# Attention: q and k squared by one activation per tile, their sums taken by the vector engine

## The chip, the cores and the metric

The kernel runs on one core of a Trainium2 chip. The core has five engines with an instruction queue each: TensorE (PE, with its weight loads PEld), VectorE (DVE), ScalarE (ACT), GpSimd (POOL) and SyncE (SP, which only issues transfers here). They wait for each other through semaphores. The metric is the device time of one execution in microseconds; lower is better.

## The reference

One transformer layer on x of shape (4, 1024, 512): a layer norm, attention with 16 heads of 128, and a mixture of experts. The change touches the attention, which is (shortened):

```python
q = (x @ wq).reshape(b, s, H, DK)
q = _rmsnorm(q, q_norm_w)
latent = x @ w_kv_down
v = latent @ wv
k_rope, k_nope = latent @ w_k_rope, latent @ w_k_nope
q = concat(_apply_rope(q[..., :DR]), q[..., DR:])
k = concat(_apply_rope(k_rope), k_nope)
k = _rmsnorm(k, k_norm_w)
scores = einsum(q, k) / sqrt(DK), masked causally
out = softmax(scores) @ v
return out @ wo
```

where `_rmsnorm(x, w)` is `x * rsqrt(mean(x * x) + 1e-6) * w`. The sums of squares in these two norms, of q and of k over 128 numbers each, are what the change computes in another way.

## The kernel before

The program prepares split weights, runs the attention of four batches, and then the mixture of experts. The attention of a batch opens with the layer norm and a projection to the latent (128 wide). Then it goes through 8 rounds, one for each pair of heads. Matrix products are made in three parts, of a high and a low part of each operand, so results go from PSUM through a "high" activation on ScalarE and a "low" subtraction on VectorE.

A round has two kinds of steps. A head step u makes tile u of q and k, 128 rows by 512 columns (two heads of q, two of k), for u from 0 to 7, and carries the transposes three tiles behind, up to u = 10. A softmax step u makes one 128-row block of scores of one head, for u from 0 to 15, with the products behind it up to u = 22. The order is written out by `plan`: head steps 0 to 6 of the next round stand between softmax steps 16 to 22 of this one, and head steps 7 to 10 before softmax steps 0 to 2. Where a batch opens, head steps 0 to 6 stand alone. Every engine runs the same order in its own queue, strictly in sequence. So there are 28 heads inside the loops (7 in each of 4 batches) and 4 that open a batch.

For a tile the engines do this (lines of the profile; L43 to L45 are the three parts of any product, L410 is any high part, L491 any low part):
- PE projects into the tile at_slot (15 products of 256 columns, L43 to L45), and later transposes the scaled tile into at_turn (L706).
- ACT squares the four quarters of the tile, each with an accumulator output into at_sums (L439), and behind it makes the high parts of the transposed tile three back (L447, L410).
- POOL adds epsilon (L397) and raises to the power of -1/2 (L402), into at_rstd.
- DVE multiplies q by its norm weights (L558), makes the low parts three tiles back (L566, L568), adds an output product to the accumulator in the steps that have one (L615), then scales k with at_rstd (L535) and rotates both (L544 twice, L549, L551). L535 and the rotation of tile u stand in head step u + 1, ahead of L558 of tile u + 1.

The first softmax step then takes row maxima (L578) and the shift (L581) on DVE, the exponential on ACT (L462), and the normalisation on DVE (L592). PE's transposes of a tile wait for the rotation and for the low parts two transposes back; its output product waits until the one before has been added (L615).

The squares of a tile and what waits for them:

```python
for k in range(4):
    last = nc.scalar.activation(squares[:, k, :], banks("qk", u)[:, k * DK:(k + 1) * DK],
                                ACT.Square, accum_out=sums[:, u, k:k + 1])
last.then_inc(summed, 1)
```

Of the kernel before, what the change touches and what calls it, by code (L numbers as in the profile page):

```python
# [6 lines left out]
ALU = mybir.AluOpType  # L7
ACT = mybir.ActivationFunctionType
AXIS_X = mybir.AxisListType.X
# [14 lines left out]
TB = S // P  # L24
# [119 lines left out]
def attention(nc, x, w_kv_down, q_norm_rows, k_norm_col, cos, sin, w_hi_dram, w_lo_dram, x2_dram):  # L144
# [56 lines left out]
    with ExitStack() as ctx:  # L201
# [6 lines left out]
        def sem(name):  # L208
            return ctx.enter_context(nc.semaphore(name))
# [69 lines left out]
        turn_hi, turn_lo = sem("at_turn_hi"), sem("at_turn_lo")  # L279
        lat_hi_done, lat_lo_done, lat_copied = (  # L280
            sem("at_lat_hi_done"), sem("at_lat_lo_done"), sem("at_lat_copied"))
        summed, eps_added, rstd_ready = sem("at_summed"), sem("at_eps_added"), sem("at_rstd_ready")
        q_scaled, kr_scaled, rope_parts, rope_done = (
            sem("at_q_scaled"), sem("at_kr_scaled"), sem("at_rope_parts"), sem("at_rope_done"))
        max_ready, shift_ready, exp_done, inv_ready, probs_ready = (
# [33 lines left out]
        def banks(kind, n):  # L319


            at = use(kind, n)
            if at < 2 * TB:
                return slot[:, at // 2 % 2, at % 2 * BANK:(at % 2 + 1) * BANK]
            return slot[:, n % 2, :]
# [81 lines left out]
        @block.scalar  # L407
        def _(act):
            def high(dst, src, signal, **more):
                nc.scalar.activation(dst, src, ACT.Copy, **more).then_inc(signal, 1)  # L410

            act.wait_ge(consts_loaded, 16 * 5)
            high(down_hi[:], down_raw[:], down_hi_done)
            act.wait_ge(k_scaled, 2)
            with act.Fori(0, B) as b:
                for t in range(TB):
                    act.wait_ge(turn_filled, batch_turns(b) + t + 1)
                    high(xT_hi[:, :, t * P:(t + 1) * P], turn[:, t % 2], turn_hi)
                for n in range(2):
                    act.wait_ge(slot_filled, batch_ring(b) + n + 1)  # L420
                    high(latT_hi[:, n * BANK:(n + 1) * BANK], slot[:, n, 0:BANK], lat_hi_done)
                for n in range(2):
                    act.wait_ge(slot_filled, batch_ring(b) + 2 + n + 1)
                    high(lat_hi[:, n * GT:(n + 1) * GT, :].rearrange("p t d -> p (t d)"), slot[:, n, 0:BANK],
                         lat_hi_done)
                act.wait_ge(x_loaded, 16 * b + 16)
                act.wait_ge(x2_stored, 16 * b)
                nc.scalar.activation(acc[:], x_in[:], ACT.Copy).then_inc(x_copied, 1)


                def step(kind, u, r, ring0, turns0):
                    if kind == "head":
                        if u < TB:
                            act.wait_ge(slot_filled, ring0 + use("qk", u) + 1)
                            if u == 0:
                                act.wait_ge(eps_added, r * TB)
                            act.wait_ge(summed, r * TB + u)
                            for k in range(4):
                                last = nc.scalar.activation(squares[:, k, :],  # L439
                                                            banks("qk", u)[:, k * DK:(k + 1) * DK],  # L440
                                                            ACT.Square, accum_out=sums[:, u, k:k + 1])
                            last.then_inc(summed, 1)
                        if u >= 3:
                            n = u - 3
                            w = turns["qkT", n]
                            act.wait_ge(turn_filled, turns0 + w + 1)
                            nc.scalar.activation(qkT_hi[:, 0:2, n * P:(n + 1) * P], turn[:, w % 2, 0:2, :],  # L447
                                                 ACT.Copy)
                            high(qkT_hi[:, 2:4, n * P:(n + 1) * P], turn[:, w % 2, 2:4, :], turn_hi,
                                 scale=k_scale[:, 0:1])  # L450
                        return

                    def exponentials():
                        if u >= STEPS:
                            return
                        _, h, t = step_of(u)
                        width = (t + 1) * P
                        act.wait_ge(shift_ready, r * STEPS + u + 1)
                        if u >= 3:
                            before = turns["probsT", u - 3, len(chunks(step_of(u - 3)[2])) - 1]  # L460
                            act.wait_ge(turn_filled, turns0 + before + 1)
                        nc.scalar.activation(probs[:, u % 3, 0:width], banks("scores", u)[:, 0:width],  # L462
                                             ACT.Exp, bias=shift[:, u % 2:u % 2 + 1], scale=rstd[:, t, h:h + 1],
                                             accum_out=row_sum[:, u % 2:u % 2 + 1]).then_inc(exp_done, 1)

                    def value_highs():
                        if u - SPLIT_LAG in pv_steps:
                            n = pv_steps.index(u - SPLIT_LAG)
                            act.wait_ge(pv_filled, r * GROUPS + n + 1)
                            high(oT_hi[:, n % 4, :], pv[:], oT_hi_done)  # L470

                    def probs_highs():
                        if 2 <= u < STEPS + 2:
                            _, h, t = step_of(u - 2)
                            j = (u - 2) % GQ
                            for c, blocks in enumerate(chunks(t)):
                                w = turns["probsT", u - 2, c]
                                act.wait_ge(turn_filled, turns0 + w + 1)
                                high(pT_hi[:, h, blocks[0]:blocks[-1] + 1, j * P:(j + 1) * P],
                                     turn[:, w % 2, 0:len(blocks), :], turn_hi)  # L480

                    probs_highs()
                    exponentials()
                    value_highs()

                rounds(act, b, step)

        @block.vector
        def _(dve):
# [9 lines left out]
            with dve.Fori(0, B) as b:  # L499
# [29 lines left out]
                def step(kind, u, r, ring0, turns0):  # L529
                    if kind == "head":  # L530
# [21 lines left out]
                                                    ALU.subtract).then_inc(rope_done, 1)  # L552
                        if u < TB:
                            tile = banks("qk", u)[:, 0:4 * DK].rearrange("p (h d) -> p h d", h=4)
                            dve.wait_ge(summed, r * TB + u + 1)
                            if u >= 4:
                                dve.wait_ge(turn_filled, turns0 + turns["qkT", u - 4] + 1)
                            nc.vector.tensor_tensor(qk[:, u % 4, 0:2, :], tile[:, 0:2, :],  # L558
                                                    q_norm[:].unsqueeze(1).to_broadcast([P, 2, DK]), ALU.mult) \
                                .then_inc(q_scaled, 1)  # L560
# [1197 lines left out]
```

## Time and profile before

| | |
|---|---|
| median of three runs | 4298.47 us (4294.73 to 4306.0) |
| the profiled execution | 4295.95 us |
| its span, first to last instruction | 4293.8 us |
| mean granted TensorE clock | 0.904 |
| busy: PE, DVE, ACT, POOL | 3455.5, 2772.3, 1794.7, 1104.8 us |

The attention takes the stretch from about 109 to 2822 us of the span. Busy shares are means over stretches with different limits, so a round is read from its timeline: each row there is one instruction with its start, its duration, its engine and line, and in brackets how long the engine had stood idle before it and what ended that. A wait for two things is put down to the later one.

### The profile page before, as it was taken

Reading aid. Unit: us, or ns where it says so; the run is one execution under the profiler, and the core shown is the slowest. Engines: PE = TensorE matmul, PEld = TensorE weight load, DVE = VectorE, ACT = ScalarE, POOL = GpSimd, SP = SyncE. Lnnn points to the kernel's source line nnn. Section 1 sums busy time; section 2 is a strip of 40 time slices with the busy share of each in tenths; the row PEclk is TensorE's granted clock in tenths of the full one; section 3 lists DMA queues with packets and bytes.
Section 4 is the critical chain, followed back from the end, with each engine's and each line's share of the span. In section 5 each row is a group of like instructions: output and inputs, shape, how many; then the busy total and the mean of one; then the engine's idle time right before and its main releaser. Section 6 shows DMA issues by size and latency. Waiting matters only on the chain. (4 is left out here: it accounts for less than half of the span.)

```text
span 4293.8 us, 75392 instructions
## 1 busy us (share of the span) xinstructions
PE 3455.5 (80%) x21030; PEld 2976.0 (69%) x21031; DVE 2772.3 (65%) x6878; ACT 1794.7 (42%) x5403; POOL 1104.8 (26%) x1668
## 2 busy tenths in 40 slices
PE   2798888798888789988788898858886999999900
PEld 1687877688787678878677787746665777777700
DVE  3678778677877678777767877745553444444544
ACT  3455555455555455555455555523322333333200
POOL 1110110111011010111011011023336556665176
PEclk6899999899999889999889999979988999999955
DMA  7101010101001110010201001034334545544277
GB/s 292 40 25 42 22 44 30 55 23 36 30 22 51 43 35 22 22 44 22 72 13 44 22 22 44 10 102 73 59 49 136 178 174 176 187 171 157 86 240 226
DMA packets 111034, 337.33 MB, mean 79 GB/s; under 512 B 16816, under 2 KB 17200, under 8 KB 105680
## 3 DMA queue, kind: packets, MB, share of 16 engines
q1 hardware_dynamic: 51472, 191.12, 14.2%
q0 software_dynamic: 31808, 94.60, 7.1%
q10 hardware_dynamic: 27648, 50.34, 3.1%
q8 instruction: 49, 0.80, 0.1%
q14 instruction: 57, 0.47, 0.0%
HBM read 241.04 MB, written 94.96 MB: 78 GB/s over the span
## 5 line engine op out<-in xcount | busy, mean ns | idle before, releaser
L397 POOL TENSOR_TENSOR at_sums_eps<-at_sums,at_att_eps 128x4 f32<-128x4 f32 x256 | 54.1, 211 | 2058.8 <-ACT at_squares L439 2058.8
L462 ACT ACTIVATE at_probs<-at_slot,at_shift,at_rstd 128x128 f32<-128x128 f32 (+7 forms) x512 | 426.3, 833 | 279.7 <-DVE at_shift L581 274.0
L410 ACT ACTIVATE at_pT_hi<-at_turn 128x512 fp32r<-128x512 f32 (+3 forms) x768 | 350.4, 494 | 417.3 <-PE at_turn L753 415.4
L753 PE MATMUL at_turn<-at_ident,at_probs 128*128 128x128 f32 x2304 | 370.0, 288 | 161.3 <-DVE at_probs L592 155.1
L439 ACT ACTIVATE at_squares<-at_slot 128x128 f32<-128x128 f32 x1024 | 268.9, 277 | 482.2 <-PE at_slot L45 482.2
L491 DVE TENSOR_TENSOR at_pT_lo<-at_turn,at_pT_hi 128x512 fp32r<-128x512 f32 (+3 forms) x768 | 401.5, 551 | 52.2 <-ACT at_pT_hi L410 47.3
L578 DVE TENSOR_REDUCE at_row_max<-at_slot 128x1 f32<-128x128 f32 (+7 forms) x512 | 383.0, 748 | 9.9 <-PE at_slot L685 9.5
L753 PEld LDWEIGHTS at_turn<-at_ident,at_probs 128*128 128x128 f32 x2304 | 257.0, 145 | 190.5 <-issue 166.4
L43 PE MATMUL at_pv<-at_pT_hi,at_lat_hi 128*128 128x256 f32 (+1 forms) x1280 | 367.7, 287 | 3.3 <-DVE at_oT_lo L491 3.0
L44 PE MATMUL at_pv<-at_pT_lo,at_lat_hi 128*128 128x256 f32 (+1 forms) x1280 | 362.1, 283 | 0.0
L45 PE MATMUL at_pv<-at_pT_hi,at_lat_lo 128*128 128x256 f32 (+1 forms) x1280 | 360.8, 282 | 0.0
L43 PE MATMUL at_slot<-at_wqk_hi,at_xT_hi 128*128 128x256 f32 x1024 | 303.7, 297 | 60.2 <-ACT at_probs L462 53.9
L43 PE MATMUL at_slot<-at_qkT_hi 128*128 128x512 f32 (+3 forms) x768 | 316.4, 412 | 0.0
L45 PE MATMUL at_slot<-at_wqk_hi,at_xT_lo 128*128 128x256 f32 x1024 | 291.9, 285 | 0.0
L44 PE MATMUL at_slot<-at_wqk_lo,at_xT_hi 128*128 128x256 f32 x1024 | 291.6, 285 | 0.0
L44 PE MATMUL at_slot<-at_qkT_lo,at_qkT_hi 128*128 128x512 f32 (+3 forms) x768 | 283.7, 369 | 0.0
L45 PE MATMUL at_slot<-at_qkT_hi,at_qkT_lo 128*128 128x512 f32 (+3 forms) x768 | 280.6, 365 | 0.0
L592 DVE TENSOR_SCALAR at_probs<-at_probs,at_row_inv 128x128 f32<-128x128 f32 (+7 forms) x512 | 266.3, 520 | 18.2
L558 DVE TENSOR_TENSOR at_qk<-at_slot,at_q_norm 128x256 f32<-128x256 f32 x256 | 107.7, 421 | 253.9 <-ACT at_squares L439 253.5
L1366 POOL TENSOR_TENSOR ex_w_lo<-ex_w_raw,ex_w_hi x31 | 211.2, 6812 | 225.5 <-ACT ex_w_hi L1421 225.5
L43 PE MATMUL ex_gate_up<-ex_w_hi,ex_rowsT_hi 128*128 x640 | 265.5, 415 | 0.0
L402 POOL TENSOR_TENSOR at_rstd<-at_sums_eps,at_minus_half 128x4 f32<-128x4 f32 x256 | 259.3, 1013 | 22.9 <-POOL at_sums_eps L397 1.3
(267 smaller groups left out, 9883.8 us busy)
## 6 DMA issues: line engine op xcount, KB each, us to landing
ex_w_raw<-in_w SPq DMA_DIRECT2D x32, 1536.0 KB, 7.8
scratch_y<-ex_y ACTq DMA_DIRECT2D x160, 256.0 KB, 2.3
at_wqk_hi<-scratch_w_hi SPq DMA_DIRECT2D x32, 640.0 KB, 3.9
at_wqk_lo<-scratch_w_lo SPq DMA_DIRECT2D x32, 640.0 KB, 5.1
at_wvo_hi<-scratch_w_hi SPq DMA_DIRECT2D x32, 512.0 KB, 3.6
at_wvo_lo<-scratch_w_lo SPq DMA_DIRECT2D x32, 512.0 KB, 4.4
pw_raw<-in_attn_w SPq DMA_DIRECT2D x8, 1280.0 KB, 7.9
at_x_in<-in_x SPq DMA_DIRECT2D x4, 2048.0 KB, 11.2
```

Of the source, the lines that this page charges most:

```text
L43: pe.matmul(out, a, b, start=start, stop=False)
L44: pe.matmul(out, a, b_rest, start=False, stop=False)
L45: last = pe.matmul(out, a_rest, b, start=False, stop=stop)
L402: nc.gpsimd.tensor_tensor(rstd[:, i, :], sums_eps[:, i, :], minus_half[:, 0:4], ALU.pow).then_inc(rstd_ready, 1)
L410: nc.scalar.activation(dst, src, ACT.Copy, **more).then_inc(signal, 1)
L439: last = nc.scalar.activation(squares[:, k, :], banks("qk", u)[:, k * DK:(k + 1) * DK], ACT.Square, accum_out=sums[:, u, k:k + 1])
L462: nc.scalar.activation(probs[:, u % 3, 0:width], banks("scores", u)[:, 0:width], ACT.Exp, bias=shift[:, u % 2:u % 2 + 1], scale=rstd[:, t, ...
L491: nc.vector.tensor_tensor(dst, src, high, ALU.subtract).then_inc(signal, 1)
L578: nc.vector.tensor_reduce(row_max[:, one], banks("scores", u)[:, 0:width], AXIS_X, ALU.max).then_inc(max_ready, 1)
L592: nc.vector.tensor_scalar(probs[:, n % 3, 0:width], probs[:, n % 3, 0:width], row_inv[:, one], None, ALU.mult).then_inc(probs_ready, 1)
L753: last = nc.tensor.transpose(turn[:, w % 2, k - blocks[0], :], probs[:, (u - 2) % 3, k * P:(k + 1) * P], ident[:])
L1366: nc.gpsimd.tensor_tensor(w_lo[:, slot, :], w_raw[:, slot, :], w_hi[:, slot, :], ALU.subtract).then_inc(w_lo_done, 1)
```

## The change

The four accumulating activations of a tile become one activation over its 512 columns, without an accumulator. A new operation of the vector engine then sums the squares over each 128 columns into at_sums. The semaphore `summed`, which POOL waits for, is now raised by that sum, and a new one, `squared`, by the activation. ScalarE waits before a tile's squares until the tile before has been summed, as before by the same semaphore; now VectorE raises it.

```diff
-        summed, eps_added, rstd_ready = sem("at_summed"), sem("at_eps_added"), sem("at_rstd_ready")
+        squared, summed, eps_added, rstd_ready = (
+            sem("at_squared"), sem("at_summed"), sem("at_eps_added"), sem("at_rstd_ready"))
...
                             act.wait_ge(slot_filled, ring0 + use("qk", u) + 1)
-                            if u == 0:
-                                act.wait_ge(eps_added, r * TB)
                             act.wait_ge(summed, r * TB + u)
-                            for k in range(4):
-                                last = nc.scalar.activation(squares[:, k, :],
-                                                            banks("qk", u)[:, k * DK:(k + 1) * DK],
-                                                            ACT.Square, accum_out=sums[:, u, k:k + 1])
-                            last.then_inc(summed, 1)
+                            nc.scalar.activation(squares[:], banks("qk", u)[:, 0:4 * DK]
+                                                 .rearrange("p (h d) -> p h d", h=4), ACT.Square) \
+                                .then_inc(squared, 1)
...
-                            dve.wait_ge(summed, r * TB + u + 1)
+                            if u == 0:
+                                dve.wait_ge(eps_added, r * TB)
+                            dve.wait_ge(squared, r * TB + u + 1)
+                            nc.vector.tensor_reduce(sums[:, u, :], squares[:], AXIS_X, ALU.add) \
+                                .then_inc(summed, 1)
```

In the queue of DVE, this is tile 4 of a head inside the loop, from the scaling of q (L558) to the end of the rotation; before:

```order
L558 TENSOR_TENSOR at_qk<-at_slot,at_q_norm 128x256 [waits at_turn_filled,at_summed]
L565 REGISTER_ALU
L566 TENSOR_TENSOR at_qkT_lo<-at_turn,at_qkT_hi 128x2x128 [waits at_turn_hi]
L568 SCALAR_TENSOR_TENSOR at_qkT_lo<-at_turn,at_k_scale,at_qkT_hi 128x2x128
L535 TENSOR_TENSOR at_qk<-at_slot,at_rstd 128x256 [waits at_rstd_ready]
L544 TENSOR_TENSOR at_turned<-at_qk,at_cos 128x128 [waits at_kr_scaled,at_q_scaled]
```

and in the changed kernel, whose line numbers differ by a few:

```order
L555 TENSOR_REDUCE at_sums<-at_squares 128x4 [waits at_squared]
L559 TENSOR_TENSOR at_qk<-at_slot,at_q_norm 128x256 [waits at_turn_filled]
L566 REGISTER_ALU
L567 TENSOR_TENSOR at_qkT_lo<-at_turn,at_qkT_hi 128x2x128 [waits at_turn_hi]
L569 SCALAR_TENSOR_TENSOR at_qkT_lo<-at_turn,at_k_scale,at_qkT_hi 128x2x128
L532 TENSOR_TENSOR at_qk<-at_slot,at_rstd 128x256 [waits at_rstd_ready]
L541 TENSOR_TENSOR at_turned<-at_qk,at_cos 128x128 [waits at_kr_scaled,at_q_scaled]
```

The sum stands ahead of the scaling of q, and the wait for ScalarE has moved to it; the scaling of k, three rows further, waits for POOL, which waits for the sum.

In the queue of ACT, the squares of tile 5 in the same head, before:

```order
L439 ACTIVATE at_squares,at_sums<-at_slot 128x128 [waits at_summed]
L439 ACTIVATE at_squares,at_sums<-at_slot 128x128 x3
L446 REGISTER_ALU
L447 ACTIVATE at_qkT_hi<-at_turn 128x2x128 [waits at_turn_filled]
L410 ACTIVATE at_qkT_hi<-at_turn,at_k_scale 128x2x128
```

and in the changed kernel:

```order
L437 ACTIVATE at_squares<-at_slot 128x512 [waits at_summed]
L443 REGISTER_ALU
L444 ACTIVATE at_qkT_hi<-at_turn 128x2x128 [waits at_turn_filled]
L411 ACTIVATE at_qkT_hi<-at_turn,at_k_scale 128x2x128
```

One row stands for four; the high parts follow it as before.

## Rows read from the trace of the kernel before

**Rows 1.** Busy time by stretch, one round: stretch, its length, each engine, granted clock, DMA

```profile
1052.00:1056.00 4.00, 4.00 (x37) 4.00 (x36) 1.28 (x5) 0.19 (x2) 0.29 (x1) 1.00 0.00 0
...
1060.00:1064.00 4.00, 4.00 (x31) 3.72 (x29) 3.86 (x13) 1.88 (x11) 1.84 (x3) 1.00 0.00 0
...
1068.00:1072.00 4.00, 2.39 (x21) 2.07 (x19) 3.15 (x13) 2.21 (x12) 1.21 (x2) 1.00 0.80 271
...
1074.00:1076.00 2.00, 0.00 (x0) 0.00 (x0) 1.72 (x6) 0.54 (x2) 0.00 (x0) 0.72 0.82 341
```

The engines stand in the order PE, PEld, DVE, ACT, POOL, with the number of instructions in brackets.

**Rows 2.** List of waits: who, for whom, us in total, times, longest

```profile
DVE at_qk L558 <- ACT at_squares L439: 253.5, 116, 5.1
```

**Rows 3.** Timeline of ACT, DVE and POOL, hand-overs at tiles 2 and 3

```profile
1051.00 0.20 POOL L397 TENSOR_TENSOR at_sums_eps<-at_sums,at_att_eps 128x4 f32<-128x4 f32 x1 [2.76 <-ACT at_squares L439]
...
1051.28 1.01 POOL L402 TENSOR_TENSOR at_rstd<-at_sums_eps,at_minus_half 128x4 f32<-128x4 f32 x1
...
1052.32 0.42 DVE L535 TENSOR_TENSOR at_qk<-at_slot,at_rstd 128x256 f32<-128x256 f32 x1 [0.34 <-POOL at_rstd L402]
...
1055.81 0.28 ACT L439 ACTIVATE at_squares<-at_slot 128x128 f32<-128x128 f32 x1 [4.88 <-PE at_slot L45]
...
1056.98 0.42 DVE L558 TENSOR_TENSOR at_qk<-at_slot,at_q_norm 128x256 f32<-128x256 f32 x1 [3.25 <-ACT at_squares L439]
...
1057.03 0.20 POOL L397 TENSOR_TENSOR at_sums_eps<-at_sums,at_att_eps 128x4 f32<-128x4 f32 x1 [4.74 <-ACT at_squares L439]
```

**Rows 4.** Timeline of DVE, tiles 3 to 7 of one head

```profile
1058.69 0.41 DVE L535 TENSOR_TENSOR at_qk<-at_slot,at_rstd 128x256 f32<-128x256 f32 x1
...
1060.01 0.42 DVE L558 TENSOR_TENSOR at_qk<-at_slot,at_q_norm 128x256 f32<-128x256 f32 x1
...
1061.07 0.41 DVE L535 TENSOR_TENSOR at_qk<-at_slot,at_rstd 128x256 f32<-128x256 f32 x1
...
1063.48 0.68 DVE L615 TENSOR_TENSOR at_acc<-at_out_ps,at_acc 128x512 f32<-128x512 f32 x1
1064.08 0.41 DVE L535 TENSOR_TENSOR at_qk<-at_slot,at_rstd 128x256 f32<-128x256 f32 x1
...
1067.10 0.41 DVE L535 TENSOR_TENSOR at_qk<-at_slot,at_rstd 128x256 f32<-128x256 f32 x1
...
1069.13 0.42 DVE L558 TENSOR_TENSOR at_qk<-at_slot,at_q_norm 128x256 f32<-128x256 f32 x1 [0.63 <-ACT at_squares L439]
...
1070.34 0.42 DVE L535 TENSOR_TENSOR at_qk<-at_slot,at_rstd 128x256 f32<-128x256 f32 x1
```

**Rows 5.** Timeline of PE and DVE, end of the same head

```profile
1064.21 0.50 PE L43 MATMUL at_out_ps<-at_wvo_hi,at_oT_hi 128*128 128x512 f32 x1
...
1070.48 0.66 PE L706 MATMUL at_turn<-at_ident,at_qk 128*128 128x128 f32 x4 [1.10 <-DVE at_qkT_lo L568]
...
1072.39 0.28 DVE L578 TENSOR_REDUCE at_row_max<-at_slot 128x1 f32<-128x128 f32 x1
```

**Rows 6.** Groups by line and shape: busy us, mean ns | idle before, releasers

```profile
L439 ACT ACTIVATE at_squares<-at_slot 128x128 f32<-128x128 f32 x1024 | 268.9, 277 | 482.2 <-PE at_slot L45 482.2
L410 ACT ACTIVATE at_pT_hi<-at_turn 128x512 fp32r<-128x512 f32 x384 | 223.5, 602 | 350.3 <-PE at_turn L753 350.3
...
L592 DVE TENSOR_SCALAR at_probs<-at_probs,at_row_inv 128x512 f32<-128x512 f32 x64 | 31.1, 486 | 2.3
...
L1119 DVE TENSOR_REDUCE ft_entry_f<-ft_entry_hot 128x16 f32<-128x512 f32 x8 | 5.5, 686 | 0.3
```

**Rows 7.** Timeline of DVE and POOL, tile 4 of the same head

```profile
1059.20 0.29 DVE L544 TENSOR_TENSOR at_turned<-at_qk,at_cos 128x128 f32<-128x128 f32 x1
...
1059.26 0.29 POOL L397 TENSOR_TENSOR at_sums_eps<-at_sums,at_att_eps 128x4 f32<-128x4 f32 x1 [0.95 <-ACT at_squares L439]
```

**Rows 8.** Timeline of DVE, tiles 0 and 7 of a head that opens a batch

```profile
818.82 0.42 DVE L535 TENSOR_TENSOR at_qk<-at_slot,at_rstd 128x256 f32<-128x256 f32 x1 [1.11 <-POOL at_rstd L402]
...
834.04 0.41 DVE L535 TENSOR_TENSOR at_qk<-at_slot,at_rstd 128x256 f32<-128x256 f32 x1
```

## The prediction

> **What bounds the kernel now.** I began with the busy times by stretch of one round of the attention loop [rows 1]. From 1052 to 1056 us TensorE is busy for all 4.00 us and VectorE for 1.28; from 1060 to 1064 TensorE for 4.00 and VectorE for 3.86; from 1068 to 1072 TensorE for 2.39 and VectorE for 3.15. So the head of a round (the eight tiles of q and k of the next pair) begins bound by TensorE and ends bound by VectorE. ScalarE, which the change relieves, is busy for 0.19 to 2.21 of the 4 us in the same three.
>
> Next the list of waits [rows 2]: VectorE waits 253.5 us in total for the squares, 116 times. That is four times in each of 28 heads inside the loop (7 in each of 4 batches) and once in each of the 4 heads that open a batch. It looks like a prize, but most of it is TensorE's time: before tile 3, VectorE waits 3.25 us and ScalarE itself waited 4.88 us for TensorE [rows 3]; of VectorE's wait the squares are only the last 1.17 us (1055.81 to 1056.98).
>
> Then VectorE's own order in the last tiles [rows 4]. From the scaling of k (L535) of tile 3 at 1058.69 it takes 1.32 us to the scaling of q (L558) of tile 4 (the rotation lies between), and 1.06 us more to L535 of tile 4 (L558, then the low parts L566 and L568). A plain tile so costs 2.38 us, and one with an output added to the accumulator (L615) 3.01 or 3.02. There is no gap in it until tile 7, where VectorE waits 0.63 us. What follows the head waits for VectorE: TensorE's transposes for L568, 1.10 us, and the softmax begins with the first row maximum at 1072.39 [rows 5].
>
> **The change part by part.**
>
> *Off ScalarE.* Four activations and their accumulator reads now hold ScalarE for 1.14 us (release of VectorE at 1056.98, less 0.03 of hand-over, less the start at 1055.81). One activation over 512 columns is not in the trace with this function; a copy of 512 columns out of PSUM takes 602 ns and a square of 128 columns 277 [rows 6], so I take 0.60, as the copy has the size. ScalarE is relieved by 0.54 us a tile, 256 tiles, 138 us of work. By itself that is worth nothing where TensorE or VectorE sets the pace, and I cost it at nothing, except at tile 3.
>
> *Onto VectorE.* One sum of 128x512 into 128x4, from SBUF. The nearest row is the same operation on the same number of elements, 128x512 into 128x16: 686 ns; the lowest candidate is a pass of the same size in the scalar form, 486 ns [rows 6]. I take 0.69, as the first row is the same operation, and keep 0.49 for the range. The next VectorE instruction starts 0.08 us before such a one ends (L615 of 0.68 at 1063.48, then L535 at 1064.08, 0.60 later [rows 4]), so the sum costs VectorE 0.61 us. The Trainium skill, VectorE: DVE Perf Modes, section on the perf-mode tier table, gives a tensor_reduce only the plain rate and a tensor_scalar on fp32 in SBUF twice that; by it the longer of the two prices holds, and the sum below stays at 4393 instead of 4358. The two rows agree with that order.
>
> *The new chain.* Before, the sums were ready whenever ScalarE had finished, mostly long before VectorE came to the tile, so POOL's work on them (add epsilon, L397; power, L402) lay beside VectorE's rotation of the tile ahead. Now the sum itself is in VectorE's queue, behind that rotation, and L535 of the same tile needs POOL's result. From the end of the sum: POOL starts 0.08 later (0.03 of hand-over, and 0.05 that POOL trails VectorE at 1057.03 against 1056.98), its second instruction starts 0.28 after the first and takes 1.01 (1051.00, 1051.28), and L535 follows 0.03 later (1052.32) [rows 3]. Together 1.40, so L535 cannot start sooner than 0.69 + 1.40 = 2.09 us after the sum starts. VectorE has 0.61 + 1.06 = 1.67 us of its own work there, so it now idles 0.42. A plain tile becomes 2.09 + 1.32 = 3.41 us. With an L615 in the gap (0.60), VectorE's own 2.27 us covers POOL, and the tile becomes 2.27 + 1.32 = 3.59.
>
> POOL's price depends on what runs beside it. One L397 took 0.29 instead of 0.20, while L544 ran on VectorE [rows 7]. The Trainium skill, SBUF — State Buffer, section "Who interferes with whom", says that a VectorE instruction with two SBUF inputs contends with a GpSimd instruction reading SBUF, and one with at most one does not. L544 has two; L558, L566 and L568, which now run beside POOL, have one in PSUM, so by that rule the short durations hold (4393), and without it 0.09 more on each hand-over (4403).
>
> *The 28 heads in the loop.* Tiles 0 to 2 fall where TensorE is full and nothing of theirs is waited for. At tile 3 VectorE still waits for TensorE: squares from 1055.81 to 1056.41, sum from 1056.44, L535 at 1058.53, against 1058.69: 0.16 gained. Tile 4 takes 3.41 against 2.38 (+1.03); tiles 5 and 6, with an L615, 3.59 against 3.01 and 3.02 (+0.58, +0.57); tile 7 3.41 against 3.24 (+0.17, since its wait of 0.63 is swallowed) [rows 4]. Sum +2.19 us. The row maximum of [rows 5] stands behind tile 7 on VectorE, and from there on the softmax is a chain through VectorE and ScalarE, so all of it shifts: 28 x 2.19 = 61.3 us.
>
> *The 4 heads that open a batch.* There is no softmax beside them. L535 goes from 818.82 (tile 0) to 834.04 (tile 7): 15.22 us for seven tiles [rows 8]. They become 7 x 3.41 = 23.87 (+8.65), and tile 0's sums come 0.18 later (0.60 + 0.03 + 0.69 against 1.14). 4 x 8.83 = 35.3 us.
>
> *Waits moved.* ScalarE now waits for VectorE's sum of the tile before, as the squares have one buffer. That sum ends over 2 us ahead of the next one's start, and an activation needs 0.6, so what is queued behind it on ScalarE (high parts, exponentials) loses nothing that VectorE waits for. L615 of tile 5 moves from 1063.48 to about 1064.94, and TensorE's next output product, at 1064.21 [rows 5], waits for it: about 1.4 us, still before VectorE reaches tile 7. The weight loads issued by SP wait for the last L535 and move by 2 us, with most of a round in hand. Nothing outside attention changes.
>
> *Sum.* 61.3 + 35.3 = 96.6 us on the profiled execution's own 4295.95 us gives 4392.6, say 4393. That execution is 2.5 us under the median of the three runs (4298.47).
>
> **Rivals.**
>
> *ScalarE's relief counts (faster).* Place: tile 7, where VectorE waits 0.63 us for the squares at 1069.13 [rows 4]. If VectorE got there with the sums of tiles 4 to 6 hidden, 0.54 us would go in each of 28 heads, 15 us: 4281. It decides in favour only if VectorE arrives less than about 0.6 us late; by the working it arrives 2 us late. Against it stands that VectorE has no gap from tile 4 on.
>
> *The softmax absorbs the shift.* If the stretch after the row maximum has slack, the 61.3 us go and the batch openings' 35.3 stay: 4331. For it: VectorE is busy only 1.72 of 2 us from 1074 to 1076 [rows 1]. Against: its waits there are for ScalarE and TensorE instructions that waited for VectorE before.
>
> *TensorE becomes slow as well.* It loses its clock after standing still: the granted clock is 1.00 to 1072 and 0.72 from 1074 to 1076, where it does nothing [rows 1]. In the new head it would stand still for some 1.4 us at the output product and 2 us behind L568. If the clock fell to its lower level before tile 7, its projection would come about 1.4 us after VectorE is ready: 28 x 1.4 = 39 us more, 4432. Against: TensorE's 1.10 us gap at 1070.48 cost no clock.
>
> *No effect.* The instruction order of the changed kernel shows the new operations in place, so it does what it says; an effect near zero (4296) would need gains that no row shows.
>
> **How the numbers follow.** The forecast, with its bounds of 4358 (sum at 0.49) and 4403 (POOL stretched), has 0.77; the absorbed shift 0.08; the slow TensorE 0.07; the relief 0.04; no effect 0.04. The range of 4355 to 4425 holds the forecast with both bounds and reaches most of the way to the slow TensorE; what lies below it is at most 0.17. About 0.3% (13 us) can be told from no change: faster 0.04, same 0.06 (with a little of the absorbed shift), slower 0.90.
>
> **What the profile will show.** Right: the sum at about 690 ns, the activation at about 600; a POOL release of L535 in nearly every plain tile, some 0.4 us each, and over 1 us in a batch's tiles 1 and 2, where L566 and L568 are missing; L535 of neighbouring tiles 3.4 us apart at a batch opening; the round longer by 2.2 us with the same softmax stretch. Wrong: L535 waiting for nothing, TensorE waiting less than before at the transposes after tile 7, or a round that keeps its length although the first row maximum moved.

## The result and the profile after

The changed kernel takes 4419.31 us (median of four runs, 4417.65 to 4424.27), against 4299.99 for the kernel before beside it: 1.0265 times as long, 95% interval 1.0243 to 1.0287. The profiled execution took 4420.69 us, with a span of 4418.9 and a mean granted clock of 0.891 (before 0.904). So the kernel lost 119 us where 97 were forecast.

The groups by line and shape of the changed kernel, columns as in [rows 6]:

```profile
L437 ACT ACTIVATE at_squares<-at_slot 128x512 f32<-128x512 f32 x256 | 153.1, 598 | 688.7 <-PE at_slot L45 535.4 <-DVE at_sums L555 153.4
L555 DVE TENSOR_REDUCE at_sums<-at_squares 128x4 f32<-128x512 f32 x256 | 174.5, 682 | 185.9 <-ACT at_squares L437 185.9
L532 DVE TENSOR_TENSOR at_qk<-at_slot,at_rstd 128x256 f32<-128x256 f32 x256 | 107.8, 421 | 53.5 <-POOL at_rstd L403 53.1
```

The activation takes 598 ns and the sum 682, as taken from [rows 6]. The list of waits of the changed kernel, columns as in [rows 2]:

```profile
DVE at_sums L555 <- ACT at_squares L437: 185.9, 88, 4.5
ACT at_squares L437 <- DVE at_sums L555: 153.4, 80, 2.9
PE at_turn L707 <- DVE at_qkT_lo L569: 111.6, 77, 2.8
DVE at_qk L532 <- POOL at_rstd L403: 53.1, 116, 1.5
```

VectorE's wait for the squares fell from 253.5 us in 116 waits [rows 2] to 185.9 in 88: in each head inside the loop the one at tile 7 has gone. The waits for POOL went from 15.3 us in 34 to 53.1 in 116. ScalarE's 153.4 us are harmless: these 80 waits stand at tiles 5 and 6 of a head inside the loop and at tiles 2 to 7 of an opening, where VectorE never waits for the squares.

The timeline of DVE and POOL in tiles 4 to 7 of one head (the answer to [rows 4] and [rows 3]):

```profile
1113.72 0.42 DVE L532 TENSOR_TENSOR at_qk<-at_slot,at_rstd 128x256 f32<-128x256 f32 x1 [0.34 <-POOL at_rstd L403]
...
1117.30 0.42 DVE L532 TENSOR_TENSOR at_qk<-at_slot,at_rstd 128x256 f32<-128x256 f32 x1
...
1120.88 0.42 DVE L532 TENSOR_TENSOR at_qk<-at_slot,at_rstd 128x256 f32<-128x256 f32 x1
...
1122.20 0.68 DVE L555 TENSOR_REDUCE at_sums<-at_squares 128x4 f32<-128x512 f32 x1
1122.80 0.42 DVE L559 TENSOR_TENSOR at_qk<-at_slot,at_q_norm 128x256 f32<-128x256 f32 x1
1122.96 0.20 POOL L398 TENSOR_TENSOR at_sums_eps<-at_sums,at_att_eps 128x4 f32<-128x4 f32 x1 [2.28 <-DVE at_sums L555]
...
1123.24 1.01 POOL L403 TENSOR_TENSOR at_rstd<-at_sums_eps,at_minus_half 128x4 f32<-128x4 f32 x1
...
1124.28 0.42 DVE L532 TENSOR_TENSOR at_qk<-at_slot,at_rstd 128x256 f32<-128x256 f32 x1 [0.34 <-POOL at_rstd L403]
```

From the sum at 1122.20 to the scaling of k at 1124.28 are 2.08 us (forecast 2.09), with POOL's two instructions between and a gap of 0.34 on VectorE that POOL ends. Tiles 5 and 6, where an output is added in that gap, follow at 3.58 and 3.58 (forecast 3.59), tile 7 at 3.40 (3.41). At an opening neighbouring scalings stand 3.41 or 3.42 us apart (the answer to [rows 8]):

```profile
863.09 0.42 DVE L532 TENSOR_TENSOR at_qk<-at_slot,at_rstd 128x256 f32<-128x256 f32 x1 [0.34 <-POOL at_rstd L403]
...
866.50 0.42 DVE L532 TENSOR_TENSOR at_qk<-at_slot,at_rstd 128x256 f32<-128x256 f32 x1 [0.34 <-POOL at_rstd L403]
```

TensorE, end of the same head (the answer to [rows 5]):

```profile
1117.44 0.50 PE L43 MATMUL at_out_ps<-at_wvo_hi,at_oT_hi 128*128 128x512 f32 x1 [1.44 <-DVE at_acc L616]
...
1126.48 1.11 PE L707 MATMUL at_turn<-at_ident,at_qk 128*128 128x128 f32 x4 [1.47 <-DVE at_qkT_lo L569]
```

The output product waits 1.44 us, as worked out. The last transposes now take 1.11 us in place of 0.66: they run at the lower clock. That leads to what was not forecast. The attention, divided at starts of VectorE's rows and summed (us; a tile stands for its scaling of k, "stretch" is from a round's first row maximum to its last, "next" from there to the first scaling of k of the next head, the rest is what lies between these pieces, and the attention's end is taken at its last row maximum; the sums are of rows printed to 0.01 us and can be 0.1 off; forecasts from the prediction's terms):

| piece | before | after | difference | forecast |
|---|---|---|---|---|
| 28 heads, scaling of k, tile 0 to 3 | 416.7 | 412.4 | -4.3 | -4.5 |
| the same, tile 3 to 7 | 326.1 | 391.3 | +65.2 | +65.8 |
| 4 openings, tile 0 to 7 | 62.2 | 95.6 | +33.4 | +34.6 |
| softmax stretch, 32 | 1276.2 | 1292.4 | +16.2 | 0 |
| next, 28 | 290.0 | 304.7 | +14.7 | 0 |
| the rest | 406.7 | 403.4 | -3.3 | +0.7 |
| end of the attention | 2777.9 | 2899.8 | +121.9 | +96.6 |

The terms of the heads and the openings are there to within 1.2 us each, and 1.0 of that 1.2 is one opening of before, which took 16.27 us in place of the 15.2 in the forecast. Two pieces that were taken as unchanged bring 30.9 more. Both lie where TensorE's granted clock is down. Ahead of the next head, the first projection in before, and then in the changed kernel with the windows around it (columns as in [rows 1]):

```profile
1116.74 0.39 PE L43 MATMUL at_slot<-at_wqk_hi,at_xT_hi 128*128 128x256 f32 x1 [1.92 <-ACT at_probs L462]
```

```profile
1088.47 0.58 PE L43 MATMUL at_slot<-at_wqk_hi,at_xT_hi 128*128 128x256 f32 x1 [1.93 <-ACT at_probs L459]
```

```profile
1086.00:1088.00 2.00, 0.54 (x5) 0.30 (x3) 1.32 (x3) 1.86 (x3) 0.00 (x0) 1.00 0.00 0
1088.00:1090.00 2.00, 1.53 (x7) 1.53 (x8) 0.49 (x2) 0.69 (x3) 0.00 (x0) 0.61 0.00 0
1090.00:1092.00 2.00, 2.00 (x12) 2.00 (x12) 0.00 (x0) 0.00 (x0) 0.00 (x0) 0.54 0.00 0
1092.00:1094.00 2.00, 2.00 (x20) 2.00 (x18) 1.21 (x4) 1.47 (x3) 0.33 (x2) 1.00 0.00 0
```

The gap is the same 1.9 us in both; what differs is that the clock fell to its lower level (1.2 of 2.4 GHz) there. "Next" is 10.3 us in 26 of the 28 rounds of before and 11.5 to 11.8 in 12 of 28 of the changed kernel.

At the start of the softmax the clock falls in every round of both kernels, after TensorE stood still. In 25 of the 32 rounds of before it falls 2.1 to 2.7 us behind the first row maximum. In the changed kernel TensorE waits 1.4 to 1.5 us three times in the last 10 us of each head inside the loop (in the head above 1.44 at the output product, 1.39 and 1.47 at the last transposes; in before 1.10 and 1.04 at the latter alone), and the clock falls from 0.4 us ahead of the row maximum to 1.0 behind it, at the openings sooner still. What counts for the stretch is when it returns. Windows of before (first row maximum at 1072.39) and of the changed kernel (1043.36), and the fourth and seventh row maximum of each:

```profile
1078.00:1080.00 2.00, 1.22 (x5) 1.14 (x5) 1.80 (x9) 1.05 (x4) 0.00 (x0) 0.50 0.00 0
1080.00:1082.00 2.00, 2.00 (x9) 1.23 (x8) 1.68 (x6) 1.27 (x4) 0.00 (x0) 0.58 0.00 0
1082.00:1084.00 2.00, 1.91 (x17) 1.62 (x15) 1.78 (x6) 1.21 (x5) 0.00 (x0) 1.00 0.00 0
```

```profile
1078.76 0.41 DVE L578 TENSOR_REDUCE at_row_max<-at_slot 128x1 f32<-128x256 f32 x1
...
1084.78 0.55 DVE L578 TENSOR_REDUCE at_row_max<-at_slot 128x1 f32<-128x384 f32 x1
```

```profile
1050.00:1052.00 2.00, 2.00 (x9) 1.59 (x9) 1.58 (x6) 1.14 (x4) 0.00 (x0) 0.50 0.00 0
1052.00:1054.00 2.00, 2.00 (x9) 1.48 (x8) 1.73 (x7) 0.83 (x3) 0.00 (x0) 0.50 0.00 0
1054.00:1056.00 2.00, 2.00 (x15) 1.67 (x14) 1.06 (x4) 1.29 (x4) 0.00 (x0) 0.92 0.00 0
```

```profile
1049.74 0.41 DVE L579 TENSOR_REDUCE at_row_max<-at_slot 128x1 f32<-128x256 f32 x1
...
1056.50 0.55 DVE L579 TENSOR_REDUCE at_row_max<-at_slot 128x1 f32<-128x384 f32 x1
```

The clock returns 9.1 to 9.5 us behind the first row maximum in 23 rounds of before, where the stretch is 39.7 to 39.9 us, and 9.8 to 11.7 in all 32 rounds of the changed kernel, where it is 40.0 to 40.8. The difference lies between the fourth and the seventh row maximum: 6.02 us here in before, 6.76 in the changed kernel. On average over the rounds, the other intervals of the stretch agree to 0.05 us. In before, the three rounds whose clock returned at 11.5 to 12.5 took 40.7 us too.

### The profile page after: what moved, and what is told of

It reads as the page before. It is cut to its first block and busy times, and to the rows that moved or that the text cites. A ratio compares the mean times of both kernels' runs of the same rounds, so it can differ in the third digit from the quotient of the medians.

```text
span 4418.9 us, 73760 instructions
## 1 busy us (share of the span) xinstructions
PE 3499.7 (79%) x21030; PEld 3013.8 (68%) x21031; DVE 2925.4 (66%) x7134; ACT 1657.0 (37%) x3611; POOL 1102.4 (25%) x1668
## 5 line engine op out<-in xcount | busy, mean ns | idle before, releaser
L398 POOL TENSOR_TENSOR at_sums_eps<-at_sums,at_att_eps 128x4 f32<-128x4 f32 x256 | 51.1, 200 | 2185.7 <-DVE at_sums L555 2185.7
L437 ACT ACTIVATE at_squares<-at_slot 128x512 f32<-128x512 f32 x256 | 153.1, 598 | 688.7 <-PE at_slot L45 535.4
L555 DVE TENSOR_REDUCE at_sums<-at_squares 128x4 f32<-128x512 f32 x256 | 174.5, 682 | 185.9 <-ACT at_squares L437 185.9
```

Source lines behind the costliest of these rows:

```text
L555: nc.vector.tensor_reduce(sums[:, u, :], squares[:], AXIS_X, ALU.add) \
```

## The experiments

All traces were read in the same pieces. Sums over the attention in us, its end, and the ratio to the kernel before on the same chip:

| kernel | tile 0-3 | tile 3-7 | openings | stretch | next | end | ratio |
|---|---|---|---|---|---|---|---|
| before | 416.7 | 326.1 | 62.2 | 1276.2 | 290.0 | 2777.9 | |
| before_again | 417.7 | 326.2 | 62.3 | 1276.6 | 290.4 | 2779.0 | 1.0001 (0.998-1.0021) |
| after | 412.4 | 391.3 | 95.6 | 1292.4 | 304.7 | 2899.8 | 1.0265 (1.0243-1.0287) |
| after_again | 412.0 | 391.1 | 95.5 | 1291.5 | 305.0 | 2899.6 | 1.0276 (1.0248-1.0304) |
| e1_no_sum | 419.3 | 319.0 | 64.7 | 1290.1 | 278.6 | 2773.5 | 1.0003 (0.9992-1.0015) |
| e2_sum_unwaited | 423.9 | 368.3 | 78.7 | 1288.4 | 317.9 | 2879.9 | 1.0243 (1.0228-1.0259) |
| e3_sum_early | 419.3 | 364.6 | 85.7 | 1298.1 | 311.1 | 2885.9 | 1.0242 (1.0226-1.0258) |
| e4_warm | 411.2 | 391.0 | 95.6 | 1297.8 | 288.2 | 2891.1 | 1.0234 (1.022-1.0248) |
| e5_warm_both | 411.1 | 391.2 | 95.5 | 1305.6 | 287.8 | 2898.1 | 1.0268 (1.024-1.0296) |
| e7_before_warm_both | 415.5 | 326.3 | 63.3 | 1298.9 | 288.0 | 2793.8 | 1.0038 (1.0022-1.0054) |
| e9_sum_twice | 424.3 | 444.0 | 98.7 | 1297.9 | 323.4 | 2995.4 | 1.0486 (1.0445-1.0527) |
| e10_warm_gaps | 411.1 | 391.2 | 95.6 | 1251.1 | 287.8 | 2845.3 | 1.0144 (1.0111-1.0177) |
| e11_before_warm_gaps | 419.2 | 326.5 | 64.3 | 1246.7 | 301.2 | 2764.2 | 0.9949 (0.9932-0.9966) |
| e12_before_warm_all | 415.6 | 326.3 | 65.3 | 1248.2 | 288.0 | 2749.2 | 0.9908 (0.9888-0.9928) |

**ScalarE's relief alone (e1).** The changed kernel with the sum taken out; the sums are a constant, set once, so the norms are not computed. What waited for the sum waits for the activation.

```diff
-                        pool.wait_ge(summed, r * TB + i + 1)
+                        pool.wait_ge(squared, r * TB + i + 1)
...
                             dve.wait_ge(squared, r * TB + u + 1)
-                            nc.vector.tensor_reduce(sums[:, u, :], squares[:], AXIS_X, ALU.add) \
-                                .then_inc(summed, 1)
```

> The changed kernel's one activation per tile on ScalarE, with no sum anywhere (the sums are a constant, so the norms are not computed: left out). This is ScalarE's relief alone. Theory (VectorE's queue sets the end of a head): squares ready 0.54 us sooner are worth about 0.4 us at tile 3 and 0.5 us more at tile 7, where VectorE waits for them, and 0.5 us at a batch's first tile: 28 x 0.7 + 4 x 0.5 = 22 us, so about 4276 against 4298 before. Rival (relief is worth nothing, as the forecast had it but for tile 3): 4285 to 4300. Either way VectorE's seven tiles at a batch opening stay at 15.2 us.

The whole time is that of before (1.0003), as the rival had it. It is not the relief's worth alone, as the part behind the attention took 1575 us in this trace, 17 to 23 more than in the other three of that chip (e2 to e4), and why isn't known; the attention itself ends 4.4 us sooner. The relief shows: 7.1 us in tiles 3 to 7, 11.4 in "next" (9.7 us in place of 10.28, about the 0.54 of relief at tile 0). Tiles 0 to 3 took 2.6 of it back, the openings, which were to stay at 15.2 us each, 2.5, and the stretch 13.9. A head that is faster, with not one microsecond added to VectorE, meets a later clock as well: it returns 10.1 to 12.0 us behind the first row maximum in 29 of 32 rounds. So it doesn't take the sum to lengthen the stretch.

**The sum's work without its chain (e2).** The kernel before, with a sum on VectorE at the same place that only ScalarE waits for (its buffer).

```diff
                             act.wait_ge(summed, r * TB + u)
+                            act.wait_ge(spare_done, r * TB + u)
...
                             dve.wait_ge(summed, r * TB + u + 1)
+                            nc.vector.tensor_reduce(spare[:, u, :], squares[:], AXIS_X, ALU.add) \
+                                .then_inc(spare_done, 1)
```

> The kernel before with its four accumulating activations, and the same sum of the squares made once more on VectorE into a spare tile. POOL does not wait for it; ScalarE waits for it before the next tile's squares. This is VectorE's time and ScalarE's new wait, without the wait through POOL and without the relief. Theory: a batch opening takes 15.2 + 7 x 0.61 = 19.5 us for its seven tiles (23.9 in the changed kernel), a head in the loop grows by 0.30 + 3 x 0.61 - 0.25 = 1.9 us: 28 x 1.9 + 4 x 4.3 = 70 us, 4368, and up to 27 us more if TensorE's clock falls as it does in the changed kernel: 4368 to 4395. No VectorE wait for POOL beyond the 15 us of before. Rival (ScalarE's wait for the sum is what costs): the loss is as in the changed kernel, 4420.

VectorE waits for POOL for 2.7 us in total, so the chain is gone. The openings grow by 16.5 us, 0.59 for each of 28 tiles (0.61 forecast); the other 16.9 of the change's 33.4 are thus the chain, with tile 0's start. Tiles 3 to 7 grow by 42.2 in place of 65.2; the other 23.0 are the chain, nearly all of it in tiles 4 and 7 (0.43 and 0.38 us a tile, 0.42 forecast). "Next" grows by 27.9, of which 16 are the sum at tile 0, which the accumulating activations ahead of it don't hide here (10.85 against 10.28 in the undisturbed rounds, 28 times), and the rest the clock. That item wasn't in the forecast: the attention ends 102.0 us later than in before, against 70, or up to 97 with the clock.

**The chain shortened (e3).** The changed kernel with the sums of tiles 4 to 7 ahead of the rotation of the tile before.

```diff
...
+                            if 4 <= u < TB:
+                                sum_squares()
...
-                            dve.wait_ge(squared, r * TB + u + 1)
-                            nc.vector.tensor_reduce(sums[:, u, :], squares[:], AXIS_X, ALU.add) \
-                                .then_inc(summed, 1)
+                            if u < 4:
+                                sum_squares()
```

> The changed kernel with the sums of tiles 4 to 7 moved on VectorE from behind the rotation of the tile ahead to just before it, so that POOL works beside the rotation. Same instructions. Theory: VectorE's wait for POOL (53 us in total) goes in these tiles; plain tiles 4 and 7 at 2.99 instead of 3.41 us; a batch opening 1.7 us shorter; in the loop 0.4 to 0.8 us a head, as tile 7's squares may then be late instead: 4419 - 7 - 11 to 22 = 4390 to 4401. Rival (the loss is VectorE's 0.61 us per tile alone, the wait for POOL is hidden anyway): 4415 to 4420.

The waits for POOL fell from 53.1 to 28.4 us, the openings by 9.9 and tiles 3 to 7 by 26.7 against the changed kernel. Half of that went: tiles 0 to 3 grew by 6.9, "next" by 6.4, the stretch by 5.7. These three go with the clock, which fell in "next" in 20 of 28 rounds (12 in the changed kernel): from tile 0 to 1 are 5.59 us where it hadn't, and up to 6.5 where it had. At tile 7 VectorE now waits 0.55 us for the squares, so that tile gained nothing. The attention ends 13.9 us sooner, where 18 to 29 were forecast.

**The second sum (e9).** A further sum of the same size, behind the first one's signal, of a constant tile.

```diff
                                 .then_inc(summed, 1)
+                            nc.vector.tensor_reduce(spare[:, u, :], down_raw[:], AXIS_X, ALU.add)
```

> The changed kernel with a second sum of the same size on VectorE, of a constant 128x512 tile into a spare one that nobody reads, right behind the first one and after its signal. Theory (a plain tile is set by the chain through GpSimd, 0.69 + 1.40 before the scaling of k, in which VectorE idles 0.42 us): in a plain tile only 0.61 - 0.42 = 0.19 us of the second sum shows, in a tile with an output added all of 0.61, and in a batch's tiles 1 and 2 nothing. The four openings grow from 95.6 by about 4 us, the stretch from tile 3 to tile 7 of the 28 heads by 28 x (2 x 0.19 + 2 x 0.61) = 45 us, from 391 to 436. Rival (VectorE's own work sets the pace in every tile): 0.61 us for each tile, the openings grow by 17 us, the 28 heads by 68 us.

The openings grew by 3.1 us (4 by the chain, 17 by VectorE's work alone), tiles 3 to 7 by 52.7 (45 or 68; 8 of them are a new wait of 0.30 us for the squares at tile 7), and the waits for POOL fell to 6.6 us: the second sum fills the gap that POOL leaves. Tiles 0 to 3 and "next" grew by another 30.6, for which there was no forecast. It holds that the chain through POOL sets a plain tile, and VectorE's work one with an output added.

**The clock ahead of the next head (e4).** Ten extra products at softmax step 15; nobody reads them.

```diff
                     value_products()
+                    extra = {STEPS - 1: 10}.get(u, 0)
+                    if extra:
+                        pe.wait_ge(out_added, r * TB + (4 if u == STEPS - 1 else 0))
+                    for _ in range(extra):
+                        nc.tensor.matmul(out_ps[:, 0:GQ * P], lat_hi[:, 0, :], xT_hi[:, 0, 0:GQ * P],
+                                         start=True, stop=True)
```

> The changed kernel with ten more products of 256 columns on TensorE (their result is never read) at the end of softmax step 15, where TensorE stands still for 1.9 us until the exponential frees the bank of the next head. Theory (the 25 us that the forecast lacks are TensorE at its lower clock): in 12 rounds the projection of tile 0 ran at the lower clock after this gap, about 1.45 us each; with the gap filled the granted clock stays at 1.00 there and 12 x 1.45 = 17 us go: about 4402. The slower start of the softmax (about 0.5 us a round) stays. Rival (the longer stretch has another cause, in VectorE or ScalarE): no change, 4419, or slower by the added products.

"Next" is 10.27 to 10.32 us in all 28 rounds: 16.5 us back, where 17 were forecast. The stretch, which was to stay, lost 5.4 of them.

**The clock at the start of the softmax, first try (e5, e7), with both kernels again.** The products of e4, and 6, 6, 12 and 8 at steps 0 to 3, in the changed kernel (e5) and in the one before (e7).

```diff
+                    extra = {STEPS - 1: 10, 0: 6, 1: 6, 2: 12, 3: 8}.get(u, 0)
```

> The kernel before, unchanged, profiled on the same chip as the kernels sent with it, so that a chip can be told from a change. On the chips of the earlier runs the kernel before took 4300 and 4338 us. If the difference belongs to the chip's later part (after the attention), the attention here ends at the 2778 us of the first trace, give or take 5, and the span after it is about 1516 or about 1555 us. If it belongs to the attention, the attention ends some 35 us later.

> The changed kernel, unchanged, on the same chip. Theory: the ratio is again 1.024 to 1.029, the heads again cost 61 us more, the batch openings 33, and the softmax stretch and the piece from it to the next head again some 25 to 30 us more. Rival: the last item was a chance of the first trace; then it is under 10 us here and the ratio about 1.022.

> The changed kernel with extra products on TensorE, whose results are never read, at softmax step 15 (10 of them) and at steps 0 to 3 (6, 6, 12 and 8), so that TensorE doesn't stand still in the two places where its granted clock fell. Theory (the 25 us beyond the forecast are the lower clock behind two idle gaps): the piece from the last row maximum to the next head is 10.3 us in all 28 heads, the softmax stretch is back at 39.7 to 39.9 us a round, the attention ends 20 to 30 us sooner than in the changed kernel, ratio to before about 1.020 to 1.023. Rival (the stretch is longer because VectorE or ScalarE carry something into it): the stretch stays at 40.0 to 40.75 us whatever the clock, and the ratio stays at 1.024 or over, as the extra products only take time.

> The kernel before with the same extra products in the same places. It is the candidate that may beat both. Theory: before loses the clock ahead of the next head in 2 of 28 rounds and little at the start of the softmax, so there is little to win: ratio 0.996 to 1.000. Rival: the extra products stand in TensorE's queue ahead of products that are waited for, and cost more than the clock gives back: ratio 1.001 to 1.005.

The two kernels came out as in their first traces, piece by piece (table), so the 30 us are no chance of a trace. "Next" is 10.3 us in all 28 rounds of e5 and e7. But the stretch got longer, by 13.2 us in e5 and 22.7 in e7, and both ratios are those of the rivals. The timeline of TensorE in e5 shows why:

```profile
1123.24 0.66 PE L707 MATMUL at_turn<-at_ident,at_qk 128*128 128x128 f32 x4 [0.71 <-DVE at_qkT_lo L569]
1126.81 0.47 PE L754 MATMUL at_turn<-at_ident,at_probs 128*128 128x128 f32 x1 [2.91 <-DVE at_probs L593]
...
1127.81 2.91 PE L766 MATMUL at_out_ps<-at_xT_hi,at_lat_hi 128*128 128x256 f32 x12
```

TensorE still stood idle for 2.91 us behind the last transposes, the clock fell, and the 12 products, at the lower clock, took 2.91 us at a place where the gap of the changed kernel is 1.44. That told nothing of the theory yet, only that the products stood in the wrong place.

**The same, in the gaps (e10, e11).** Products behind the last transposes of a head, 14 in the changed kernel (e10) and 16 in the one before (e11), 7 at step 2 and none at step 3. The changed kernel keeps the 6 at steps 0 and 1 and the 10 at step 15; e11 has none there. The diff is that of e10.

```diff
                             last.then_inc(turn_filled, 1)
+                        if u == TB + 2:
+                            pe.wait_ge(out_added, r * TB)
+                            for _ in range(14):
+                                nc.tensor.matmul(out_ps[:, 0:GQ * P], lat_hi[:, 0, :],
+                                                 xT_hi[:, 0, 0:GQ * P], start=True, stop=True)
                         return
...
+                    extra = {STEPS - 1: 10, 0: 6, 1: 6, 2: 7}.get(u, 0)
```

> The changed kernel with extra products on TensorE, whose results are never read, that fit the gaps instead of outlasting them: 10 at softmax step 15 as before, 6 at steps 0 and 1, 14 behind the last transposes of a head, where TensorE then stands idle for 2.46 us, and 7 at step 2. Theory (the longer softmax stretch is the clock that comes back 9.9 to 11.2 us behind the first row maximum in place of 9.2): the clock stays at 1.00 there, the fifth to seventh row maxima are 4.1 us apart or less in every round (4.16 in most rounds of before, 4.46 to 5.1 in the changed kernel), the stretch is 39.7 us a round or less, and the attention ends 25 to 32 us sooner than in the changed kernel: ratio 1.020 to 1.022. Rival (products of any kind in that place delay what stands behind them, and the clock gives nothing back): the stretch is 40.3 us or over, as with the extra products at steps 0 to 3.

> The kernel before with 16 such products behind the last transposes of a head and 7 at step 2, none elsewhere. Theory: the clock, which in every round of before falls to 0.50 some 2 us behind the first row maximum and returns at 9.2, stays up; the stretch shrinks from 39.7 to 39.0 to 39.6 us and the kernel gets 5 to 20 us faster, ratio 0.995 to 0.999. Rival: at the low clock VectorE sets the pace of these steps in any case, or the extra products delay the transposes: ratio 1.000 to 1.004.

TensorE in e10, then its windows, then the fourth and seventh row maximum (first one at 1026.06):

```profile
1026.20 0.66 PE L707 MATMUL at_turn<-at_ident,at_qk 128*128 128x128 f32 x4 [0.71 <-DVE at_qkT_lo L569]
1026.61 1.92 PE L712 MATMUL at_out_ps<-at_xT_hi,at_lat_hi 128*128 128x256 f32 x14
1029.77 0.33 PE L759 MATMUL at_turn<-at_ident,at_probs 128*128 128x128 f32 x1 [1.24 <-DVE at_probs L593]
```

```profile
1030.00:1032.00 2.00, 1.46 (x12) 1.21 (x11) 1.32 (x6) 0.84 (x4) 0.00 (x0) 1.00 0.00 0
1032.00:1034.00 2.00, 1.40 (x8) 1.12 (x9) 1.93 (x8) 1.40 (x6) 0.00 (x0) 1.00 0.00 0
1034.00:1036.00 2.00, 2.00 (x15) 1.59 (x14) 1.89 (x8) 1.30 (x4) 0.00 (x0) 1.00 0.00 0
```

```profile
1032.44 0.41 DVE L579 TENSOR_REDUCE at_row_max<-at_slot 128x1 f32<-128x256 f32 x1
...
1037.60 0.55 DVE L579 TENSOR_REDUCE at_row_max<-at_slot 128x1 f32<-128x384 f32 x1
```

The clock stays at 1.00, the two row maxima are 5.16 us apart, and the stretch is 38.9 us in 25 of 32 rounds; in the other 7 the clock fell once more, returned at 9.1 to 9.6 and they took 39.7 to 39.9. Against the changed kernel 41.3 us go from the stretch and 16.9 from "next": more than forecast, as the clock had cost the kernel before too. In e11 the stretch shrank by 29.5 us, but "next" grew by 11.2, with 11 rounds at 11.3 to 11.8.

**Both gaps in the kernel before (e12).** The products of e11 and the ten of e4; the diff is against e11.

```diff
-                    extra = {2: 7}.get(u, 0)
+                    extra = {STEPS - 1: 10, 2: 7}.get(u, 0)
```

> The kernel before with the extra products in both gaps: 10 at softmax step 15, 16 behind the last transposes of a head, 7 at step 2. With the latter two alone the softmax stretch went to 38.9 us a round, but the piece from the last row maximum to the next head was 11.3 to 11.8 us in 11 of 28 rounds in place of 10.28. Theory: with step 15 it is 10.28 in all 28, the stretch stays at 38.9, the attention ends at about 2750 us (before 2778), ratio 0.991 to 0.994. Rival: the 10 products at step 15 cost as much as they give back where the sums don't delay the head: ratio 0.995 or over.

"Next" is 10.27 to 10.31 in all 28 rounds, the attention ends at 2749.2 us, and the ratio is 0.9908: 4275.23 against 4314.24 us. This version beats both kernels.

## Why the prediction was right, and where it fell short

*The chain and its terms: right.* The sum is 682 ns, the chain 2.08 us, plain tiles 3.41, tiles with an output 3.58; e2 and e9 take the work and the chain apart. The bound of 0.49 us for the sum is out. The Trainium skill, VectorE: DVE Perf Modes, perf-mode tier table, gives a tensor_reduce the plain rate alone, and the trace agrees as far as it goes: 682 ns, against 486 for a pass in the scalar form [rows 6]. L398 beside VectorE took 198 to 203 ns in all 256 cases (in before 37 of 256 took over 210), so the upper bound (a stretched POOL, +10 us) is out too. The Trainium skill, SBUF — State Buffer, section "Who interferes with whom", has a VectorE instruction with at most one SBUF input (outside its 2-port modes) leave GpSimd alone, and the trace agrees.

*The step that failed:* "from there on the softmax is a chain through VectorE and ScalarE, so all of it shifts". The shift itself was right: a head's delay passes on in full (from tile 7 to the first row maximum the 32 rounds take 65.6 us before and 65.9 after). But a shifted stretch was taken as one of the same length, and the softmax start and the projection of the next head depend on TensorE's clock, which the delay moves. Measured: 16.2 us in the stretch and 14.7 in "next". That the clock is the cause is shown in two ways. In the nine traces without products at the start of the softmax (both kernels twice, e1 to e4, e9; 288 rounds), the stretch goes with the clock's return whatever the edit: 39.7 to 39.9 us where it returns before 9.6 us behind the first row maximum, 39.9 to 40.3 up to 10.4, 40.3 to 40.6 up to 11.0, 40.5 to 40.7 up to 11.5, and 40.7 to 40.9 beyond. That leaves little room for something that VectorE or ScalarE carry into it. And with the clock held up in most rounds of both kernels, 41.3 + 16.9 = 58.2 us come back in the changed kernel (e10) and 28.0 + 2.0 = 30.0 in the one before (e12), what the products cost already taken off; the difference of 28.2 covers the missing 30.9 but for 2.7. The attentions of e10 and e12 differ by 96.1 us, where the sum said 96.6; so near a match is partly luck, as seven late clocks against two remain in them, and e10 has the 6 and 6 products at steps 0 and 1 that e12 lacks. It is partly luck as well that the time lay in the range: 30.9 of the 121.9 us had no term in the sum, and the upper bound that took them in reached towards a slow TensorE at another place.

*The rivals.* "TensorE becomes slow as well" named the right resource in the wrong place: in the heads inside the loop the clock stayed up to tile 7, and it was lost behind that, for 31 us in place of 39. ScalarE's relief gave nothing at tile 7, as argued: VectorE no longer waits for the squares there. Without the sum it would have given little either: in e1 tiles 0 to 7 and "next" win 15.9 us, and the later clock in the stretch takes 13.9. The softmax absorbed nothing.

*Waits moved.* The output product's 1.44 us, and ScalarE's wait without a follower: as forecast.

*The openings* of e1, e11 and e12 are together 2 to 3 us longer than those of before, with no sum in them, and this too goes with the clock. In ten of their twelve, and in one of the four of before, it returned 0.1 to 1.3 us ahead of tile 0's scaling of k, and the opening took 16.0 to 16.5 us; in the other five it had returned 2.5 us ahead or more, or not fallen, and they took 15.2 to 15.5.

*Left open:* what decides in which rounds the clock falls ahead of the next head, as the idle gap there is the same in all.

## What to carry to other kernels

Work moved to another engine can cost more than its duration where a third engine's result hangs on it: add the whole chain (here sum, epsilon and power) to the receiving engine's period, and look for what fills the gap. Where TensorE idles and loses its clock in every round, a delay elsewhere can change when the clock falls and returns, so a stretch that is "only shifted" should be priced at both clock levels. A few unread products in such a gap paid here (0.9908), where they kept the clock up; behind its fall they cost time (e5, e7).

## What the runs showed of the hardware

The same idle gap of 1.92 us on TensorE cost the clock in 2 rounds of 28 in before and in 12 in the changed kernel: its length alone doesn't decide.

The first four experiments ran on a chip where the kernel before took 4337.61 us, not 4300. The part behind the attention took 1552 to 1575 us in their traces, against 1516 to 1531 in all others, while the heads' terms agreed; a difference of whole times between chips says nothing of a change, and ratios on one chip do.
